# Score products over all 128 rows of the q and k stacks, with the unused rows zeroed once

**Profile.** How to read it: one execution, slowest core, us unless ns; L and a number is a source line. 1 busy time by engine, 2 the same in 40 slices (tenths; PEclk the granted TensorE clock), 3 DMA queues, 4 the chain that set the end, 5 groups by cost and what they waited for, 6 DMA issues and landing times. The chain is left out here.

```text
span 1388.7 us, 25729 instructions
## 1 busy us (share of the span) xinstructions
PE 983.5 (71%) x7037; PEld 879.3 (63%) x7037; DVE 871.9 (63%) x2081; ACT 588.0 (42%) x1248; POOL 764.5 (55%) x1057
## 2 busy tenths in 40 slices
PE   4367887777878887777851017888999999856653
PEld 4356666666766676666541017788998999746653
DVE  5134565655665566565652206997887778649998
ACT  1234454545444445443320105666666666522220
POOL 4222236556565655655477104888888888822332
PEclk9667887887776777876665557999999999968886
DMA  5334444544455444445222595445555555357774
GB/s 132 96 102 115 129 121 143 157 152 153 146 163 152 142 153 154 149 147 159 95 94 98 220 314 180 145 156 177 179 173 175 184 177 177 88 196 272 255 264 151
DMA packets 137041, 223.35 MB, mean 161 GB/s; under 512 B 18367, under 2 KB 109673, under 8 KB 132844
## 3 DMA queue, kind: packets, MB, share of 16 engines
q1 hardware_dynamic: 110156, 165.74, 39.7%
q0 software_dynamic: 21408, 51.18, 9.9%
q10 hardware_dynamic: 5376, 5.25, 1.1%
HBM read 130.59 MB, written 98.10 MB: 165 GB/s over the span
## 5 line engine op out<-in xcount | busy, mean ns | idle before, releaser
L1421 PE MATMUL ps_gu<-x_hi,gu_s 128*96 128x256 f32 x1272 | 283.7, 308 | 62.9 <-DVE act L1402 54.9
L1188 POOL DMA_INDIRECT yk_scratch<-y_sb,ids x254 | 272.4, 1073 | 69.7 <-issue 52.5
L678 DVE TENSOR_REDUCE mx<-ps 128x2 f32<-128x512 f32 x256 | 175.0, 685 | 202.5 <-PE ps L882 202.2
L351 POOL DMA_INDIRECT xs_scratch<-rows,slot_u x192 | 191.7, 998 | 117.0 <-issue 102.6
L1421 PEld LDWEIGHTS ps_gu<-x_hi,gu_s 128*96 128x96 f32 x1272 | 202.5, 178 | 65.5 <-issue 50.7
L519 ACT ACTIVATE pt<-ps 128x512 f32<-128x512 f32 x256 | 151.4, 597 | 180.1 <-PE ps L892 134.9
L1421 PE MATMUL ps_gu<-x_lo,gu_s 128*96 128x256 f32 x636 | 189.6, 298 | 0.0
L892 PE MATMUL ps<-q_st,k_st 80*128 80x256 f32 x512 | 143.7, 371 | 51.0 <-DMA q_st<-max_scratch 50.2
L882 PE MATMUL ps<-k_st,q_st 80*128 80x256 f32 x512 | 140.5, 364 | 28.0 <-issue 22.0
L892 PEld LDWEIGHTS ps<-q_st,k_st 80*128 80x128 f32 x512 | 102.4, 248 | 78.7 <-DMA q_st<-max_scratch 49.0
L1435 PE MATMUL ps_x<-ident,xin 128*128 128x128 f32 x508 | 82.5, 286 | 79.8 <-DMA xin<-xs_scratch 66.2
(11 more groups left out here) (192 smaller groups left out, 2167.6 us busy)
## 6 DMA issues: line engine op xcount, KB each, us to landing
xin<-xs_scratch SPq DMA_DIRECT2D x127, 264.0 KB
wres<-yk_scratch SPq DMA_DIRECT2D x16, 1536.0 KB, 6.9
q_st<-qk_scratch SPq DMA_DIRECT2D x64, 256.0 KB
k_st<-qk_scratch SPq DMA_DIRECT2D x64, 256.0 KB
xs_scratch<-padt SPq DMA_DIRECT2D x33, 264.0 KB, 2.9
qk_scratch<-qk_hi SPq DMA_DIRECT2D x64, 128.0 KB
qk_scratch<-qk_lo SPq DMA_DIRECT2D x64, 128.0 KB
wres<-in_wall SPq DMA_DIRECT2D x1, 5120.0 KB, 27.5
```

Of the source, the lines that this page charges most:

```text
L351: g.indirect_dma_start(out=xs_dram, out_offset=bass.IndirectOffsetOnAxis(ap=slot_u[:, n.p, j, k:k + 1], axis=0), in_=rows[:, n.p, j, k], i ...
L678: v.tensor_reduce(mx[:, :, h], ps1[h % 2][:], axis=AX.X, op=ALU.max).then_inc(s["max_done"], 1)
L1188: g.indirect_dma_start(out=yk_dram, out_offset=bass.IndirectOffsetOnAxis(ap=ids[:, c % IB, i:i + 1], axis=0), in_=y_sb[:, c % YB, i], in_o ...
L1421: ins = t.matmul(out, a, b, start=start and i == 0, stop=stop and i == len(terms) - 1)
```

**Starting point.**

| what | before |
|---|---|
| median of 3 runs | 1387.68 us (1386.31 to 1394.27) |
| the profiled execution | 1390.39 us |
| its span | 1388.7 us |
| TensorE products busy | 983.5 us (71%) |
| VectorE busy | 871.9 us (63%) |
| GpSimd busy | 764.5 us (55%) |
| ScalarE busy | 588.0 us (42%) |
| mean granted TensorE clock | 0.797 |

**Task.**

```python
q = (x @ Wq.T + bq).reshape(b, s, h, dh)
k = (x @ Wk.T + bk).reshape(b, s, h, dh)
...
q = q * jnp.cos(rot)
k = k * jnp.sin(rot)
scores = jnp.einsum('bshd,bthd->bhst', q, k) / np.sqrt(dh).astype(np.float32)
scores = scores * spiral_weight[None, :, None, None]
attn = jax.nn.softmax(scores, axis=-1)
```

**Change tried.**

`ROWS`, 128, takes the place of `STACK`, 80, as the number of rows that both score products read. VectorE sets rows 64 to 127 of both stacks (two parities, 16 heads, 256 columns: 8192 elements in each partition) to zero once, before the other constants; the queue that fills the stacks and TensorE wait for it. Rows 64 to 79 are then overwritten by the stacks' loads, rows 80 to 127 stay zero.

```diff
--- before.py
+++ after.py
@@ -42,6 +42,7 @@
 MAX_ROW = 32
 GAP = PART_ROWS[1] - MAX_ROW - 2
 STACK = 80
+ROWS = P
 MAX_BANK = (0, 0, 1, 2)
 
 ROUTED = dict(sc1=1, sc=2, top=3, idx=4, idxf=5, ksum=6, keps=7, kinv=8, place=9, slotf=10)
@@ -200,7 +201,7 @@
 
         names = """c_loaded mod_loaded w_loaded b_loaded ident_zero ident_done iota_int iota_done
             c_exp_done silu_c mod_ready mod_done mod_step rot_step trig_done wsplit bias_done blocks_set
-            zeros_set consts_stored stacks_set v_ones moments_set
+            zeros_set rest_zero consts_stored stacks_set v_ones moments_set
             ln_stats ln_aggr half_v seed rstd z_ready zT_ready h1_ready h1_lo_ready
             q_ready k_ready q_evac k_evac qk_split q_stored k_stored v_ready v_evac
             scores1 max_done mxT_ready nmx_hi nmx_ready scores2 probs pv_done o_evac
@@ -242,6 +243,7 @@
                 .then_inc(s["consts_stored"], 16)
 
             sp.wait_ge(s["zeros_set"], 1)
+            sp.wait_ge(s["rest_zero"], 2)
             for st, r0, blk in ((q_st, MAX_ROW + 2, zero_blk), (k_st, MAX_ROW + 2, zero_blk),
                                 (k_st, MAX_ROW, ones_blk)):
                 rows = GAP if blk is zero_blk else 2
@@ -269,6 +271,7 @@
                                  .partition_broadcast(P)).then_inc(s["bc_loaded"], 16)
                 if n1:
 
+                    ge(sp, s["rest_zero"], 2)
                     for half in range(KD):
                         wait_apart(sp, stacked[n1.p][half], n1.pair * STACK_LOADS, s["sp_apart"])
                     for i in range(2):
@@ -559,6 +562,8 @@
             dve.wait_ge(s["silu_c"], 2)
             v.tensor_tensor(cT_sb[:], cT_sb[:], c_exp[:], ALU.mult).then_inc(s["silu_c"], 1)
 
+            for st in (q_st, k_st):
+                v.memset(st[64:P].bitcast(F32), 0.0).then_inc(s["rest_zero"], 1)
             v.memset(v_aug[:], 1.0).then_inc(s["v_ones"], 1)
 
             v.memset(mv[:], 1.0).then_inc(s["moments_set"], 1)
@@ -875,11 +880,12 @@
 
                 if h % 8 == 0:
                     ge(pe, s["stacks_set"], 16 * 6)
+                    ge(pe, s["rest_zero"], 2)
                     pe.wait_ge(stacked[n.p][h // 8], (n.pair + 1) * STACK_LOADS)
                     ge(pe, s["modT_done"], 1)
                 ge(pe, s["max_done"], n.n * H + h - 1)
                 for i in range(TT):
-                    ins = t.matmul(ps1[h % 2][:, i], q_st[0:STACK, n.p, h, i * P:(i + 1) * P], k_st[0:STACK, n.p, h],
+                    ins = t.matmul(ps1[h % 2][:, i], q_st[0:ROWS, n.p, h, i * P:(i + 1) * P], k_st[0:ROWS, n.p, h],
                                    start=True, stop=True)
                 ins.then_inc(s["scores1"], 1)
 
@@ -889,7 +895,7 @@
                     pe.wait_ge(max_rows[h // HG], n.done(16))
                 ge(pe, s["probs"], n.n * H + h - 1)
                 for i in range(TT):
-                    ins = t.matmul(ps2[h % 2][:, i], k_st[0:STACK, n.p, h, i * P:(i + 1) * P], q_st[0:STACK, n.p, h],
+                    ins = t.matmul(ps2[h % 2][:, i], k_st[0:ROWS, n.p, h, i * P:(i + 1) * P], q_st[0:ROWS, n.p, h],
                                    start=True, stop=True)
                 ins.then_inc(s["scores2"], 1)
 
```

**Estimate beforehand.** It took attention to have no full engine, with maxima, exponentials, transfers and score products waiting on each other in turn. Products 0 us and start path 12.5 us: 1387.7 + 12.5 = 1400.2 us; predicted 1399 us, range 1362 to 1405 us.

**After the run.**

| what | before | after |
|---|---|---|
| median (13 runs each) | 1386.31 us (1382.4 to 1394.27) | 1398.87 us (1396.06 to 1403.49) |
| the profiled execution | 1390.39 us | 1398.18 us |
| its span | 1388.7 us | 1396.4 us |
| TensorE products busy | 983.5 us | 945.9 us |
| VectorE busy | 871.9 us | 881.0 us |

The account below looks back on a forecast made before the run.

Parts of the forecast that it names:

- more rows do not lengthen a product: Attention's score products: at the high clock 128 rows show 0.28 us, an 80-row pair 0.41, so rows add no time.
- everything behind VectorE's preparation moves by the clearing: Start path: clearing of 14.1 us less 1.6 us idle delays modulation, first projection and all behind by 12.5 us.
- The row of the smaller clearing: Start path: v_aug's clearing, 2048 elements in 1.76 us, gave the pace for the 14.1 us estimate.
- the zero stores and the next load of x: Start path: also held until the clearing is done, they move along and should cost no more.
- the rows bring nothing in the likeliest case: Attention's score products: nothing is removed, so the products themselves bring 0 us; gain only by the granted clock.
- The rival that was priced: Attention: clock rises earlier with all rows filled, perhaps 29 us won, giving 1371 us; faster by over 1% had 0.25.
- Its clock term: Rival's term in attention: 117 us of low-clock time at twice the pace gives 58 us if TensorE set the end.

**Why the prediction came out right, and where two of its steps did not.**

The measured cause of the slower time is the clearing's place on the start path. With the clearing alone, and the products back on 80 rows, the kernel took 1404.31 us beside 1385.27 us before, and attention's end moved by 15.9 us; with both clearings moved behind the modulation it took 1387.56 us with 80 rows and 1382.98 us with 128.

- That more rows do not lengthen a product held: at the high clock a pair of 128-row products shows 0.41 us, as one of 80 rows did. The Trainium skill, "TensorE: Matmul & The Clock Gate", LDWEIGHTS (loading the stationary operand), says of the weight load that its columns count and not its contraction rows. The trace agrees: at the high clock the weight loads of a pair of score products show 0.30 us with 80 rows and with 128.
- That everything behind VectorE's preparation moves by the clearing held, but the term was sized at 12.5 us and measured 15.7. The two clearings took 13.76 us against 14.1 estimated; missed were the idle 1.76 and 1.66 us ahead of them. The row of the smaller clearing had its share of this, 0.38 us of idle time ahead of 1.76, and the sum left it out: 8 x (1.76 + 0.38) = 17.1 us, less the 1.55 us of idle time on the path, gives 15.6. That the zero stores and the next load of x, held along with it, cost no more held too: with the clearing alone attention's end moved by 15.9 us, its start by 15.7.
- That the rows bring nothing in the likeliest case failed: the step left the clock as it was, keeping a rise as a rival. The rise came. With 128 rows TensorE fell to the low clock about as often but stayed there 5.5 us in the mean instead of 8.7. In every run compared the clock is 0.783 to 0.805 with 80 rows and 0.817 to 0.833 with 128, wherever the clearing stands. With the clearing fixed in either place, 128 rows end attention 3.6 and 4.5 us earlier than 80.
- The rival that was priced, 29 us won by a faster clock, had the right direction at far too large a size: the clock does come back sooner with all rows read, though no run shows by what way. Its clock term came near: it took 117 us of low-clock time to run at twice the pace, 58 us less, and with the same late clearing and only the rows changed, low-clock time shrank by 96 us of the 600 us read and TensorE's busy time by 42.5 us. What it missed is the share that counts: it took half, and attention ended 4.5 us earlier, a tenth; the rest turned into waits, above all for the transfers of the maxima and of the stacks.

The forecast of 1399 us (its own sum gave 1400.2) beside 1398.87 us measured is thus partly luck. The start path cost 3.2 us more than the sum had, the clock gave back about 4 us that it did not have, and the kernel before took 1386.3 us by 13 runs where the sum began from 1387.7 by three. In the traces the two effects of the change are 15.9 - 3.6 = 12.3 us.

**What to carry to other kernels.**

A one-time clearing is cheap or dear by where it stands: on an engine whose first results everything waits for, 15.7 us of it moved the end by as much, while in idle time of the same engine before the first use it cost nothing measurable. In this kernel rows of zeros raised TensorE's granted clock without lengthening a product, from about 0.795 to 0.824, but the time follows only as far as TensorE sets the pace: look at which wait ends last before pricing a clock.

**What the runs showed of the hardware.**

- With all else equal, the granted clock rose when the score products read 128 rows instead of 80, though the added rows hold zeros and TensorE's recorded busy time went down (481.30 to 438.85 us of 600, clock 0.75 to 0.83). It was not low less often (34 and 36 stretches) but for less long (8.7 and 5.5 us in the mean). By what way the rows act on the clock no run here shows, nor whether rows other than zeros would do more. The Trainium skill says in "TensorE: Matmul & The Clock Gate", What's actually happening, that "the default state is throttled, and activity releases the throttle". The trace agrees in that the low level follows pauses and ends during work: with 128 rows a pair of products took 0.77 us right behind a pause of 4.17 us, and 0.40 us further on in the same unbroken work.
- A clearing of 8192 elements on 64 partitions took 6.88 us, as much per element as the 2048 elements on 128 partitions did (0.84 and 0.86 ns), and VectorE was idle for 1.66 to 1.76 us ahead of each such clearing, in both places where it was tried. The gap grows with the clearing: ahead of the 2048 elements it was 0.38 us in the kernel before and 0.49 us after. Gap and clearing together come to 1.04 and 1.05 ns per element with 8192, and 1.04 and 1.10 with 2048, so here a clearing is priced with the gap ahead of it. What fills the gap the profile does not show.
